# Selective-scan kernel with a hand-written step schedule: the last quarter of the first output product moved three steps earlier, with the copies that follow it

## The chip, the cores and the metric

The kernel runs on one core of a Trainium2 chip. The metric is the device time of one execution in microseconds (us), taken as the median of several executions.

## The reference

The program is a macaron block on an input of 4 sequences x 2048 tokens x 512 channels, in float32: a gated feed-forward layer, a selective-scan mixer and the same feed-forward layer again, each behind a layer norm and with a residual. The change touches the mixer alone. Cut to what matters, with 1024 inner channels and 16 states per channel:

```python
xz = x_in @ W_in                       # 512 -> 2 x 1024
x, z = split(xz)
x = silu(depthwise_conv4(x) + conv_b)
Bm, Cm = split(x @ W_x)                # 16 + 16 per token
delta = softplus(x @ W_dt + b_dt)
h = exp(delta * A) * h + delta * Bm * x     # scan over time, 16 states
y = (h * Cm).sum(states) + x * D
out = (y * silu(z)) @ W_out + residual      # 1024 -> 512
```

## The kernel before

The mixer works in chunks of 256 tokens, 8 chunks to a sequence, 32 in all; chunk 0 of a sequence starts from a zero state. Channels lie on the partitions, in ND = 8 blocks of 128. The 16 states of a block are taken in four groups of four, so a chunk has NU = 32 steps of four states. All five engines walk the same list of steps; one pass over it is called a body here, body c being the one that scans chunk c. There is no scheduler. For each unit of side work a list (`OUT_AT`, `RES_AT`, `EVAC_AT`, `GATE_AT`, ...) says at which step each engine issues it. A number of NU or more means that the unit of chunk c is issued in body c+1, at that number less 32; a negative one that it belongs to a body before. Engines run their own instructions in order and meet at semaphores.

In step n of a body:

- GpSimd multiplies B by delta*u for two steps at a time (L977) and, some steps later, half of the scanned states by C (L995).
- ScalarE computes the decays exp(delta*A) for the four states into PSUM (L1193), two for the first half and two for the second half of the step. Three PSUM banks hold them, so ScalarE can be at most some one and a half steps ahead of VectorE; before it refills a bank it keeps the last state (L1137, L1117). Behind the first half it issues the side work RELU (L1100, L1101), the first tap of the convolution (`first_tap`, L1037) and the copies of y (L1048, L1054). Behind the second half come `copy_z`, `copy_out` (L1080), `residual` (L1075), exp, log and, at steps 5, 13, 21 and 29, two silus between two table loads (L1223, L1228).
- VectorE runs four scans (L1276), one or two products with C (L1289, L1298), the other taps of the convolution (L1254) and, at steps 2, 6, 10, ..., the gating y*silu(z) of one block (L1262).
- TensorE issues, in this order within a step: parts of the output product (L1406), the products with W_dt (L1396, steps 0, 4, 8, ...), the gate half of W_in (L1378, steps 1, 5, 9, ...), the input half of W_in (L1367, steps 3, 7, 11, ...), and the transposing sums of the states that the others have left, those of step n-4 (`mx_hp` or `mx_hx`) and of step n-3 (`mx_hc`), all L1426. At steps 1, 5, 9, ... it turns y back (L1454).

The output product of a chunk has two halves of 128 tokens (j = 0, 1), and each half four parts of two blocks. All eight parts accumulate in one PSUM bank, `ps_c`. Half 0 starts when `residual(c, 0)` has put the residual into the bank; its last part takes blocks 6 and 7 and needs the gating of block 7. Then `copy_out(c, 0)` takes the bank, `residual(c, 1)` refills it for half 1, and `copy_out(c, 1)` takes it again. `out_product` waits on `s_g`, the count of gated blocks. The gating of block 7 stands at step NU + 6 of its chunk, that is at step 6 of the next body:

```python
YG_AT = [NG * b + NG + 6 for b in range(ND)]
pe.wait_ge(s_g, ND * c + (bs[-1] + 1))      # in out_product
```

The input product at step 7 feeds the first tap on ScalarE at step 8, behind which the second pair of decays of step 8 is queued. In the sums of step n-3, the first group of a block waits until the block two before it has been gated, as both use one bank; TensorE meets this in steps 3, 7, 11, ...

Of the kernel before, what the change touches and what calls it, by code (L numbers as in the profile page):

```python
# [17 lines left out]
ACT = mybir.ActivationFunctionType  # L18
# [6 lines left out]
ND = DI // P  # L25
# [13 lines left out]
NG = DS // SG  # L39
NU = NG * ND  # L40
# [648 lines left out]
def mixer_phase(nc, hT_pad, xs_in, ahead, w_dt, w_out, w_k, mu_r, mu_k, bc_dram, out):  # L689
# [8 lines left out]
    with ExitStack() as ctx:  # L698
        def sb(n, shape):
            return ctx.enter_context(nc.sbuf_tensor(f"mx_{n}", shape, F32))  # L700

        def sem(n):
            return ctx.enter_context(nc.semaphore(f"mx_{n}"))
# [8 lines left out]
        u = sb("u", [P, 2, ND, T])  # L712
# [4 lines left out]
        gy = sb("gy", [P, 2, ND, T])  # L717
# [27 lines left out]
        s_cq = sem("conv_ready")  # L745
        s_u = sem("u_ready")
# [22 lines left out]
        s_zc = sem("z_copied")  # L769
        s_zs = sem("z_silu")  # L770
# [14 lines left out]
        GATE_AT = [NG * b - 11 for b in range(ND)]  # L785
        BC_AT, CLEAR = [-10], -1
        DU_AT = [NG * b - 2 for b in range(ND)]
        SB = 2
        DT_AT = [NG * b - 8 for b in range(ND)]
        U_SILU_AT = [SB * NG * k - NU - 3 for k in range(ND // SB)]  # L790
        Z_SILU_AT = [SB * NG * k - 3 for k in range(ND // SB)]
        YT_AT = [NG * b + NG + 5 for b in range(ND)]
        BACK_AT = [NG * b + NG + 5 for b in range(ND)]
        YG_AT = [NG * b + NG + 6 for b in range(ND)]
        OUT_AT = [NU - 6, NU - 2, NU + 2, NU + 10, NU + 13, NU + 14, NU + 15, NU + 18]
        OUT_PARTS = len(OUT_AT) // TJ
        LAST_OUT_AT = [24, 26]
        RES_AT = [NU - 7, NU + 12]
        EVAC_AT = [NU + 12, NU + 20]
        TAPS, ZCOPY, COPY = 1, 1, 2  # L800
        RELU, EXP, LOG, ADD = 2, 2, 3, 5
        KEEP_LAG, SUMC_LAG, SUM_LAG = 1, 3, 4
# [30 lines left out]
        def due(units, n, i, lag=0):  # L833

            shifts = [s for s in (2, 1, 0, -1) if not isinstance(i, int) or 0 <= i + s <= LAST]
            return [(b, s) for s in shifts for b, at in enumerate(units) if at + lag == n - NU * s]

        def due_before(units, n, lag=0):

            return [(b, c) for c in (1, 0) for b, at in enumerate(units) if at + lag + NU * c == n]  # L840
# [5 lines left out]
        def y_sum(b):  # L846
            return ps_y[b % 2][:, 0:T]
# [181 lines left out]
        def _(act):  # L1029
            A = nc.scalar  # L1030
# [7 lines left out]
                             scale=cw[:, 0, b:b + 1]).then_inc(s_c0, 1)  # L1038

            def silu_u(c, cp, k):  # L1040
                q = u[:, cp, SB * k:SB * (k + 1), :]
                act.wait_ge(s_cq, ND * c + SB * (k + 1))
                A.activation(q, q, ACT.Silu).then_inc(s_u, SB)

            def copy_y(c, b):

# [2 lines left out]

            def skip(c, cp, b):  # L1050

                act.wait_ge(s_u, ND * (c + 1))
                act.wait_ge(s_yt, ND * c + (b + 1))
                A.activation(y_sum(b), u[:, cp, b, :], ACT.Copy, scale=d_sb[:, b:b + 1]).then_inc(s_yd, 1)  # L1054

# [5 lines left out]
                A.activation(gy[:, cp, b, :], m_bank(b)[:, 0:T], ACT.Copy).then_inc(s_zc, 1)  # L1061

            def silu_z(c, cp, k):
                q = gy[:, cp, SB * k:SB * (k + 1), :]
                act.wait_ge(s_zc, ND * c + SB * (k + 1))
                A.activation(q, q, ACT.Silu).then_inc(s_zs, SB)

            def residual(c, j):

# [7 lines left out]
            def copy_out(c, j):  # L1077

                act.wait_ge(s_po, TJ * c + (j + 1))
                A.activation(xo[:, j, :], ps_c[:, :], ACT.Copy).then_inc(s_o, 1)  # L1080
# [8 lines left out]
            def copy_bc(c):  # L1089
                act.wait_ge(s_pb, c + 1)  # L1090
                if not is0(c):
                    act.wait_ge(s_bcd, 16 * c)
                A.activation(bc[:, :], ps_c[0:2 * DS, 0:T], ACT.Copy).then_inc(s_bc, 16)
# [13 lines left out]
            def log(c, b):  # L1107
                act.wait_ge(s_en, ND * c + (b + 1))
                A.activation(en[:, b % 2, :], en[:, b % 2, :], ACT.Ln, bias=1.0).then_inc(s_sp, 1)
# [34 lines left out]
            def prologue():  # L1144
                act.wait_ge(s_wv, 16 * 6)
                A.preload_act_table_set("silu_and_others")
                for n in range(EARLIEST, 0):
# [20 lines left out]
                    for b, c in due_before(DT_AT, n, LOG):  # L1168
                        if b > 0:
                            log(c, b)  # L1170
                    if due_before(Z_SILU_AT, n):
                        A.preload_act_table_set("silu_and_others")
                    for k, c in due_before(U_SILU_AT, n):
                        silu_u(c, c, k)
                    for k, c in due_before(Z_SILU_AT, n):
                        silu_z(c, c, k)
                    if due_before(Z_SILU_AT, n):
                        A.preload_act_table_set("natural_log_exp_and_others")

            def body(i, par, first):  # L1180
                for n in range(NU):
# [3 lines left out]
                    for half in range(2):  # L1185
                        p = 2 * n + half
                        if in_psum(before(p)):
                            keep_psum(i, p)
                        else:
                            bank_scanned(i, p)  # L1190
                        for k in range(SD):
                            s = SG * g + SD * half + k
                            ins = A.activation(ps_da[DA_BANK[p]][:, k, :], dl[:, b % NL, :], ACT.Exp, scale=a_sb[:, b, s:s + 1])  # L1193
                        ins.then_inc(s_da, 1)
                        if half == 0:
                            for bb, s in due(DT_AT, n, i, RELU):
                                relu(i + s, bb)
                            for bb, s in due(IN_AT, n, i, TAPS):
                                first_tap(i + s, (par + s) % 2, bb)
                            for bb, s in due(YT_AT, n, i):  # L1200
                                copy_y(i + s, bb)
                                skip(i + s, (par + s) % 2, bb)
# [8 lines left out]
                    for bb, s in due(BC_AT, n, i, COPY):  # L1211
                        copy_bc(i + s)
                    for j, s in due(EVAC_AT, n, i):
                        copy_out(i + s, j)
                    for j, s in due(RES_AT, n, i):
                        if not (isinstance(i, int) and i + s == LAST):
# [3 lines left out]
                    for bb, s in due(DT_AT, n, i, LOG):  # L1220
                        log(i + s, bb)
                    if due(Z_SILU_AT, n, i):
                        A.preload_act_table_set("silu_and_others")  # L1223
                        for k, s in due(Z_SILU_AT, n, i):
                            silu_z(i + s, (par + s) % 2, k)
                        for k, s in due(U_SILU_AT, n, i):
                            silu_u(i + s, (par + s) % 2, k)
                        A.preload_act_table_set("natural_log_exp_and_others")  # L1228

            def epilogue():  # L1230
                for n in range(NU):
                    if n < KEEP_LAG:
                        keep(LAST, NU + n - KEEP_LAG)
                    for b in due_after(YT_AT, n):
                        copy_y(LAST, b)
                        skip(LAST, LAST % 2, b)
# [116 lines left out]
        def _(pe):  # L1353
# [57 lines left out]
            def last_out_product(j, bs):  # L1411

                if bs[0] == 0:
                    pe.wait_ge(s_rl, ND * (LAST + 1))
                pe.wait_ge(s_g, ND * LAST + (bs[-1] + 1))
                for b in bs:
                    ins = M.matmul(ps_m[j][:, :], gy[:, LAST % 2, b, j * P:(j + 1) * P], w_out_sb[:, b, :],
                                   start=(b == 0), stop=(b == ND - 1), skip_group_check=True)
                if bs[-1] == ND - 1:
                    ins.then_inc(s_po, 1)  # L1420
# [55 lines left out]
            def body(i, par, first):  # L1476
                for n in range(NU):
                    if isinstance(i, int) and i == LAST and n in LAST_OUT_AT:
                        k = LAST_OUT_AT.index(n)
                        for j in range(TJ):  # L1480
                            last_out_product(j, range(2 * k, 2 * k + 2))
                    for part, s in due(OUT_AT, n, i):
                        if isinstance(i, int) and i + s == LAST:
# [86 lines left out]
def program(nc, inp, w_in, conv_w, conv_b, w_x, w_dt, b_dt, w_out, a_mat, d_vec, w_r, w_k, w_v, mu_r, mu_k, out):  # L1570
    xs = nc.dram_tensor("xs_scratch", (BATCH, SEQ, DM), F32).ap()
    x2 = nc.dram_tensor("x2_scratch", (BATCH, SEQ, DM), F32).ap()
    hT_pad = nc.dram_tensor("hT_scratch", (P, NB, BATCH * ROW), F32).ap()
    bc_dram = nc.dram_tensor("bc_scratch", (2 * DS, T), F32).ap()
    with ExitStack() as ctx:
        ahead = Ahead(nc, ctx, w_in, conv_w, conv_b, w_x, b_dt, d_vec, a_mat)
        ffn_phase(nc, "f1", inp, w_r, w_k, w_v, mu_r, mu_k, xs, ahead, hT_pad)
        mixer_phase(nc, hT_pad, xs, ahead, w_dt, w_out, w_k, mu_r, mu_k, bc_dram, x2)
        ffn_phase(nc, "f2", x2, w_r, w_k, w_v, mu_r, mu_k, out, ahead)
# [22 lines left out]
```

## Time and profile before

| | |
|---|---|
| median of 3 executions | 5214.08 us (5213.57 to 5218.16) |
| the profiled execution | 5218.16 us |
| its span, from first to last instruction | 5216.4 us |
| mean granted TensorE clock | 0.970 |
| busy: PE, DVE, ACT, POOL | 90%, 88%, 75%, 74% |

PE is TensorE, PEld its weight loads, DVE VectorE, ACT ScalarE and POOL GpSimd. In a row of a timeline stand the start in us, the duration in us, the engine, the line, the operation, the tiles written and read, the shape, the count of instructions merged into the row, and in brackets how long the engine sat idle before it and what released it. Instructions of one engine overlap a little, so a row's start to the next row's start is what it takes in a queue that is full. The bodies of the mixer fill the stretch from 714 to 4570 us. An ordinary one takes some 122 us; the first of a sequence some 116.

### The profile page before, as it was taken

What the parts mean: (1) busy time and instruction counts of PE and PEld (TensorE: products, weight loads), DVE (VectorE), ACT (ScalarE), POOL (GpSimd) and SP (SyncE); (2) the same over time, 40 slices, a digit from 0 to 9 for tenths busy, and PEclk for the clock granted to TensorE, in tenths of its full rate; (3) what the DMA queues carried; (4) which work ended last, traced back from release to release, by engine and by line L of the source; (5) the groups of instructions that cost most, each with busy time, mean ns of one, the idle gap of its engine ahead of it and who ended that gap; (6) DMA issues with size and microseconds to landing.
All of it is one profiled execution on the core that took longest, in us unless ns stands there. A gap on an engine that the chain in (4) does not pass through costs nothing. (4 is left out here: it accounts for less than half of the span.)

```text
span 5216.4 us, 79788 instructions
## 1 busy us (share of the span) xinstructions
PE 4712.5 (90%) x23936; PEld 3785.9 (73%) x23936; DVE 4591.1 (88%) x7668; ACT 3935.3 (75%) x9848; POOL 3878.5 (74%) x1637
## 2 busy tenths in 40 slices
PE   8999989989988988899889898889989998879999
PEld 6777767777776767777677777677777776668887
DVE  6777669999999999999999999999999999977775
ACT  5556568888888888888888888888888888844443
POOL 1111059999999999999999999999999999931110
PEclk9999999999999999999999999999999999989999
DMA  3222231111111111111111111111111111111111
GB/s 83 92 78 81 101 110 46 45 46 47 54 56 54 50 46 46 46 46 46 49 51 50 46 48 56 55 53 49 46 46 45 46 46 45 66 54 55 65 57 41
DMA packets 137378, 291.90 MB, mean 56 GB/s; under 512 B 23280, under 2 KB 40688, under 8 KB 136944
## 3 DMA queue, kind: packets, MB, share of 16 engines
q1 hardware_dynamic: 136944, 286.75, 16.4%
q8 instruction: 195, 3.19, 0.2%
q14 instruction: 239, 1.96, 0.1%
HBM read 218.53 MB, written 68.18 MB: 55 GB/s over the span
## 5 line engine op out<-in xcount | busy, mean ns | idle before, releaser
L977 POOL TENSOR_TENSOR mx_dbu<-mx_bs,mx_du 128x2048 f32<-128x2048 f32 (+1 forms) x513 | 2324.0, 4530 | 139.5 <-DVE mx_hp L1276 138.8
L1193 ACT ACTIVATE mx_ps_da<-mx_dl,mx_a 128x256 f32<-128x256 f32 x4096 | 1777.2, 465 | 79.3 <-DVE mx_hp L1276 41.4
L1276 DVE TENSOR_TENSOR_SCAN mx_ps_da<-mx_ps_da,mx_hst,mx_dbu 128x256 f32<-128x256 f32 x2016 | 1405.7, 737 | 153.1 <-ACT mx_ps_da L1193 151.2
L1276 DVE TENSOR_TENSOR_SCAN mx_hp<-mx_ps_da,mx_hst,mx_dbu 128x256 f32<-128x256 f32 x1568 | 1146.8, 731 | 15.2 <-ACT mx_ps_da L1193 15.2
L995 POOL TENSOR_TENSOR mx_hp<-mx_hp,mx_cs 128x1024 f32<-128x1024 f32 (+1 forms) x512 | 1068.6, 2094 | 1.4 <-ACT mx_hst L1117 1.4
L1396 PE MATMUL mx_ps_m<-mx_u,mx_w_dt 128*128 128x256 f32 x4096 | 932.8, 381 | 3.5 <-issue 3.5
L1378 PE MATMUL mx_ps_m<-mx_hT,mx_w_in 128*128 128x256 f32 x2048 | 579.5, 432 | 311.6 <-DVE mx_u L1254 311.4
L1396 PEld LDWEIGHTS mx_ps_m<-mx_u,mx_w_dt 128*128 128x128 f32 x4096 | 764.4, 192 | 97.1 <-issue 4.2
L1378 PEld LDWEIGHTS mx_ps_m<-mx_hT,mx_w_in 128*128 128x128 f32 x2048 | 408.1, 208 | 429.6 <-DVE mx_u L1254 361.5
L1289 DVE TENSOR_TENSOR mx_hc<-mx_ps_da,mx_cs 128x512 f32<-128x512 f32 x1024 | 683.1, 667 | 0.4 <-issue 0.2
L1426 PE MATMUL mx_ps_y<-mx_ident,mx_hc 128*128 128x128 f32 x4096 | 635.2, 279 | 50.3 <-DVE mx_gy L1262 50.3
L1426 PEld LDWEIGHTS mx_ps_y<-mx_ident,mx_hp 128*128 128x128 f32 x3584 | 451.4, 144 | 274.8 <-POOL mx_hp L995 108.8
L1426 PE MATMUL mx_ps_y<-mx_ident,mx_hp 128*128 128x128 f32 x3584 | 554.5, 278 | 79.0 <-POOL mx_hp L995 79.0
L247 POOL TENSOR_TENSOR f_rstd<-f_ve,f_half 128x4 f32<-128x4 f32 x48 | 48.4, 1008 | 682.8 <-DVE f_ve L414 682.8
L1426 PEld LDWEIGHTS mx_ps_y<-mx_ident,mx_hc 128*128 128x128 f32 x4096 | 493.0, 145 | 64.4 <-DVE mx_gy L1262 33.2
L1367 PE MATMUL mx_ps_m<-mx_hT,mx_w_in 128*128 128x259 f32 x2048 | 503.3, 389 | 5.2 <-PEq L60 3.2
L1137 ACT ACTIVATE mx_hst<-mx_ps_da 128x2 f32<-128x2 f32 x1022 | 172.0, 168 | 417.6 <-DVE mx_hc L1289 413.3
L1406 PE MATMUL mx_ps_c<-mx_w_out,mx_gy 128*128 128x512 f32 x992 | 467.8, 594 | 0.0
L1367 PEld LDWEIGHTS mx_ps_m<-mx_hT,mx_w_in 128*128 128x128 f32 x2048 | 379.5, 194 | 73.9 <-issue 17.7
L1254 DVE SCALAR_TENSOR_TENSOR mx_u<-mx_ps_m,mx_cw,mx_u 128x256 f32<-128x256 f32 x768 | 355.2, 463 | 31.2 <-ACT mx_u L1037 30.5
L253 POOL TENSOR_TENSOR mx_w_in<-f_xhT 128x2048 f32<-128x2048 f32 x30 | 110.1, 3669 | 324.7 <-ACT f_xhT L303 324.7
L1406 PEld LDWEIGHTS mx_ps_c<-mx_w_out,mx_gy 128*128 128x128 f32 x992 | 171.0, 193 | 118.6 <-issue 118.6
(128 smaller groups left out, 7632.6 us busy)
## 6 DMA issues: line engine op xcount, KB each, us to landing
mx_bs<-bc_scratch SPq DMA_DIRECT2D x128, 512.0 KB, 4.6
mx_cs<-bc_scratch SPq DMA_DIRECT2D x128, 512.0 KB, 3.7
mx_hT<-hT_scratch SPq DMA_DIRECT2D x32, 518.0 KB, 4.1
hT_scratch<-f_h2T SPq DMA_DIRECT2D x16, 1024.0 KB, 8.9
mx_xo<-xs_scratch SPq DMA_DIRECT2D x32, 512.0 KB, 3.7
x_scratch<-mx_xo SPq DMA_DIRECT2D x32, 512.0 KB, 2.9
f_x<-in_L_attn_inp SPq DMA_DIRECT2D x12, 1024.0 KB, 6.5
xs_scratch<-f_x SPq DMA_DIRECT2D x12, 1024.0 KB, 4.3
```

Of the source, the lines that this page charges most:

```text
L977: G.tensor_tensor(dbu[:, n % NM:n % NM + k].rearrange("p n s t -> p (n s) t"), bs[:, g:g + k].rearrange("p n s t -> p (n s) t"), bcast(du[ ...
L995: G.tensor_tensor(h, h, cs[:, g:g + k, SD:SG, :], ALU.mult).then_inc(s_pr, k - 1 + step_to(n))
L1137: A.activation(hst[:, b, SG * g:SG * g + SD], ps_da[DA_BANK[p]][:, :, T - 1], ACT.Copy).then_inc(s_kd, 1)
L1193: ins = A.activation(ps_da[DA_BANK[p]][:, k, :], dl[:, b % NL, :], ACT.Exp, scale=a_sb[:, b, s:s + 1])
L1254: V.scalar_tensor_tensor(out=q, in0=in_bank(b)[:, step:step + T], scalar=cw[:, step, b:b + 1], in1=q, op0=ALU.mult, op1=ALU.add).then_inc( ...
L1276: ins = V.tensor_tensor_scan(da if in_psum(p) else hp[:, n % NH, k, :], da, dbu[:, n % NM, s, :], 0.0 if first else hst[:, b, SG * g + s:S ...
L1289: V.tensor_tensor(hc[:, n % NC, :, :], ps_da[DA_BANK[2 * n]][:, :, :], cs[:, g, 0:SD, :], ALU.mult).then_inc(s_m2, 1)
L1367: ins = M.matmul(in_bank(b)[:, 0:TH], w_in_sb[:, f, b * P:(b + 1) * P], hT[cp][:, f, :], start=(f == 0), stop=(f == NB - 1))
L1378: ins = M.matmul(m_bank(b)[:, 0:T], w_in_sb[:, f, DI + b * P:DI + (b + 1) * P], hT[cp][:, f, PAD_L:PAD_L + T], start=(f == 0), stop=(f == ...
L1396: ins = M.matmul(m_bank(b)[:, 0:T], w_dt_sb[:, k, b * P:(b + 1) * P], u[:, cp, k, :], start=(k == 0), stop=(k == ND - 1))
L1406: ins = M.matmul(ps_c[:, :], gy[:, cp, b, j * P:(j + 1) * P], w_out_sb[:, b, :], start=False, stop=(b == ND - 1), skip_group_check=True)
L1426: ins = M.matmul(y_sum(b)[:, j * P:(j + 1) * P], pair[:, k, j * P:(j + 1) * P], ident[:, :], is_transpose=True, start=(first and k == 0 an ...
```

## The change

In the lists, the last part of half 0 of the output product goes from step 10 of the next body to step 7, and the first part of half 1 from step 13 to step 11. `copy_out(c, 0)` and `residual(c, 1)` go from step 12 to step 9. The other parts and the second copy stay. The wait in `skip`, which needs the silu of u for its block, asks for the pair of blocks that holds its own and no longer for all eight. The constant SB = 2 is written as 2, which changes no instruction.

```diff
@@ -785,18 +785,17 @@
-        SB = 2
         DT_AT = [NG * b - 8 for b in range(ND)]
-        U_SILU_AT = [SB * NG * k - NU - 3 for k in range(ND // SB)]
-        Z_SILU_AT = [SB * NG * k - 3 for k in range(ND // SB)]
+        U_SILU_AT = [2 * NG * k - NU - 3 for k in range(ND // 2)]
+        Z_SILU_AT = [2 * NG * k - 3 for k in range(ND // 2)]
...
-        OUT_AT = [NU - 6, NU - 2, NU + 2, NU + 10, NU + 13, NU + 14, NU + 15, NU + 18]
+        OUT_AT = [NU - 6, NU - 2, NU + 2, NU + 7, NU + 11, NU + 14, NU + 15, NU + 18]
...
-        RES_AT = [NU - 7, NU + 12]
-        EVAC_AT = [NU + 12, NU + 20]
+        RES_AT = [NU - 7, NU + 9]
+        EVAC_AT = [NU + 9, NU + 20]
@@ -1038,9 +1037,9 @@
             def silu_u(c, cp, k):
-                q = u[:, cp, SB * k:SB * (k + 1), :]
-                act.wait_ge(s_cq, ND * c + SB * (k + 1))
-                A.activation(q, q, ACT.Silu).then_inc(s_u, SB)
+                q = u[:, cp, 2 * k:2 * k + 2, :]
+                act.wait_ge(s_cq, ND * c + (2 * k + 2))
+                A.activation(q, q, ACT.Silu).then_inc(s_u, 2)
@@ -1049,7 +1048,7 @@
             def skip(c, cp, b):
-                act.wait_ge(s_u, ND * (c + 1))
+                act.wait_ge(s_u, ND * c + 2 * (b // 2) + 2)
                 act.wait_ge(s_yt, ND * c + (b + 1))
@@ -1061,9 +1060,9 @@
             def silu_z(c, cp, k):
-                q = gy[:, cp, SB * k:SB * (k + 1), :]
-                act.wait_ge(s_zc, ND * c + SB * (k + 1))
-                A.activation(q, q, ACT.Silu).then_inc(s_zs, SB)
+                q = gy[:, cp, 2 * k:2 * k + 2, :]
+                act.wait_ge(s_zc, ND * c + (2 * k + 2))
+                A.activation(q, q, ACT.Silu).then_inc(s_zs, 2)
```

## Rows read from the trace of the kernel before

**Rows 1.** The page's busy time, share of the span and instruction count by engine.

```profile
PE 4712.5 (90%) x23936; PEld 3785.9 (73%) x23936; DVE 4591.1 (88%) x7668; ACT 3935.3 (75%) x9848; POOL 3878.5 (74%) x1637
```

**Rows 2.** The waits of DVE, ACT and PE, 1000 to 4500 us: total, times, longest.

```profile
DVE mx_ps_da L1276 <- ACT mx_ps_da L1193: 162.1, 117, 2.8
...
ACT mx_u L1037 <- PE mx_ps_m L1367: 65.6, 54, 1.6
...
PE mx_ps_y L1426 <- DVE mx_gy L1262: 46.8, 53, 1.1
```

**Rows 3.** The timeline of DVE: stalls of steps 14 and 30, two rows each.

```profile
1006.56 1.40 DVE L1276 TENSOR_TENSOR_SCAN mx_ps_da<-mx_ps_da,mx_hst,mx_dbu 128x256 f32<-128x256 f32 x2 [2.27 <-ACT mx_ps_da L1193]
1008.18 0.75 DVE L1276 TENSOR_TENSOR_SCAN mx_hp<-mx_ps_da,mx_hst,mx_dbu 128x256 f32<-128x256 f32 x1 [0.23 <-ACT mx_ps_da L1193]
...
2040.94 1.40 DVE L1276 TENSOR_TENSOR_SCAN mx_ps_da<-mx_ps_da,mx_hst,mx_dbu 128x256 f32<-128x256 f32 x2 [1.36 <-ACT mx_ps_da L1193]
2042.66 0.75 DVE L1276 TENSOR_TENSOR_SCAN mx_hp<-mx_ps_da,mx_hst,mx_dbu 128x256 f32<-128x256 f32 x1 [0.32 <-ACT mx_ps_da L1193]
...
2102.41 1.40 DVE L1276 TENSOR_TENSOR_SCAN mx_ps_da<-mx_ps_da,mx_hst,mx_dbu 128x256 f32<-128x256 f32 x2 [2.18 <-ACT mx_ps_da L1193]
2104.14 0.75 DVE L1276 TENSOR_TENSOR_SCAN mx_hp<-mx_ps_da,mx_hst,mx_dbu 128x256 f32<-128x256 f32 x1 [0.32 <-ACT mx_ps_da L1193]
...
4417.92 1.40 DVE L1276 TENSOR_TENSOR_SCAN mx_ps_da<-mx_ps_da,mx_hst,mx_dbu 128x256 f32<-128x256 f32 x2 [1.83 <-ACT mx_ps_da L1193]
4419.55 0.75 DVE L1276 TENSOR_TENSOR_SCAN mx_hp<-mx_ps_da,mx_hst,mx_dbu 128x256 f32<-128x256 f32 x1 [0.23 <-ACT mx_ps_da L1193]
```

**Rows 4.** The timeline of PE in the body that starts at 2048 us, steps 6 to 10.

```profile
2071.38 0.60 PE L1426 MATMUL mx_ps_y<-mx_ident,mx_hc 128*128 128x128 f32 x4
2071.97 2.02 PE L1367 MATMUL mx_ps_m<-mx_hT,mx_w_in 128*128 128x259 f32 x8
...
2075.52 0.66 PE L1426 MATMUL mx_ps_y<-mx_ident,mx_hc 128*128 128x128 f32 x4 [1.09 <-DVE mx_gy L1262]
...
2082.95 3.48 PE L1378 MATMUL mx_ps_m<-mx_hT,mx_w_in 128*128 128x256 f32 x8 [2.44 <-DVE mx_u L1254]
...
2087.55 1.88 PE L1406 MATMUL mx_ps_c<-mx_w_out,mx_gy 128*128 128x512 f32 x4
2089.27 0.60 PE L1426 MATMUL mx_ps_y<-mx_ident,mx_hp 128*128 128x128 f32 x4
```

**Rows 5.** The timeline of DVE in the same body: the gating of step 6 and the third scan of step 8.

```profile
2074.99 0.40 DVE L1262 TENSOR_TENSOR mx_gy<-mx_ps_y,mx_gy 128x256 f32<-128x256 f32 x1
...
2079.77 0.72 DVE L1276 TENSOR_TENSOR_SCAN mx_hp<-mx_ps_da,mx_hst,mx_dbu 128x256 f32<-128x256 f32 x1
```

**Rows 6.** The timeline of ACT in the same body, steps 8, 10 and 12.

```profile
2076.67 0.55 ACT L1037 ACTIVATE mx_u<-mx_ps_m,mx_cb,mx_cw 128x256 f32<-128x256 f32 x1
...
2078.15 0.87 ACT L1193 ACTIVATE mx_ps_da<-mx_dl,mx_a 128x256 f32<-128x256 f32 x2
...
2085.45 0.17 ACT L1137 ACTIVATE mx_hst<-mx_ps_da 128x2 f32<-128x2 f32 x1 [1.18 <-DVE mx_hc L1289]
...
2092.10 0.56 ACT L1037 ACTIVATE mx_u<-mx_ps_m,mx_cb,mx_cw 128x256 f32<-128x256 f32 x1 [1.21 <-PE mx_ps_m L1367]
...
2092.76 0.87 ACT L1193 ACTIVATE mx_ps_da<-mx_dl,mx_a 128x256 f32<-128x256 f32 x2
...
2093.67 0.57 ACT L1080 ACTIVATE mx_xo<-mx_ps_c 128x512 f32<-128x512 f32 x1
...
2094.88 0.86 ACT L1193 ACTIVATE mx_ps_da<-mx_dl,mx_a 128x256 f32<-128x256 f32 x2
```

**Rows 7.** Stretches of the same body: busy us (and count) of PE, PEld, DVE, ACT, POOL; clock.

```profile
2079.00:2083.00 4.00, 1.56 (x12) 1.19 (x11) 4.00 (x9) 3.16 (x11) 4.00 (x1) 1.00 0.00 0
2083.00:2086.00 3.00, 3.00 (x8) 2.44 (x9) 3.00 (x6) 1.79 (x6) 3.00 (x3) 0.55 0.01 3
```

## The prediction

> **What bounds the kernel now.** I read the page first, for the engines' shares, then the waits of each engine over the middle of the mixer, then the timelines of one ordinary body. The shares alone don't decide: PE shows the most busy time, but its matmuls overlap. DVE is the most loaded of the elementwise engines with 88% of a span that includes two feed-forward phases [rows 1]. The waits show what an ordinary body is: DVE waits for almost nothing but the decays of ACT [rows 2]. ACT has spare time and is held back by its three banks; so DVE sets the pace, and it loses time only where ACT falls behind. The timeline of DVE shows where that is: in the step after each pair of silus, when ACT has spent its lead on two table loads. Two of the four stalls of a body matter here. After step 29 (seen in step 30) DVE stands 1.36 + 0.32 = 1.68 us. After step 13 (seen in step 14) it stands 2.18 + 0.32 = 2.50 us, or 2.06 us in some bodies [rows 3]. Of the 30 bodies 1 to 30, 19 are of the longer kind and 11 of the shorter; the first of the one and the last of the other stand in the rows.
>
> The difference between step 14 and step 30 has its cause on ACT. Just ahead of the silus of step 13 it does the two wide copies of step 12, which take from 2093.67 to 2094.88, 1.21 us, before the decays of step 13 can start. It also came late to step 12: the first tap waited 1.21 us for an input product [rows 6].
>
> The second thing to see is how far PE runs ahead. In step 7 it does the input product, then the sums, and there waits 1.09 us for the gating of block 7 [rows 4]; VectorE begins that gating, which stands in step 6 of every engine's list, at 2074.99 [rows 5]. 53 such waits are found in the window, 46.8 us in all, none of them over 1.1 us [rows 2]. PE is thus ready for step 7 three and a half us before the gating is done, and fills that time with the input product.
>
> **The change part by part.** *Last part of half 0, step 10 to step 7.* It stands ahead of the input product of step 7 and needs that same gating. The wait is not new, but what is queued behind it is: the input product, both sums, then the W_dt product. PE is free at about 2071.97 and the gating lets it go at 2075.52, so the idle time grows from 1.09 to about 3.5 us in one piece, and the input product, which ran in that time, runs after it. The parts that the move issues: one output part takes 1.72 us in a full queue (2087.55 to 2089.27), the input product 2.02 us [rows 4]. So it ends at 2075.52 + 1.72 + 2.02 = 2079.26 instead of 2073.99.
>
> Who waits for it is the first tap of step 8 on ACT, which now starts at 2076.67. Its delay is 2.59 us. Behind the tap stand the keep and the second decays of step 8. From a tap that waited to its decays ACT took 0.66 us (2092.10 to 2092.76), and the decays 0.87 us [rows 6]. They are then ready at 2079.26 + 0.66 + 0.87 = 2080.79. DVE takes them at 2079.77 today, without a wait [rows 5]. The stall is 1.0 us: most of the delay is covered by ACT's wait for a bank ahead of 2078.15 and by its lead, and 1.0 is what is left over.
>
> *The clock behind the longer idle time.* After 2.44 us of idle PE the gate product of step 9 took 3.48 us, and the granted clock was 0.55 in 2083 to 2086 us, against 1.00 in the four us before [rows 4, 7]; the input product, of about the same size, takes 2.02. The lower level is half of the 2.4 GHz, so that fall cost 1.5 us. An idle stretch of 3.5 us in step 7 should bring it too, and there the output part and the input product are what it hits. Bounds: 0, if it doesn't fall or falls before the work comes, and 1.5 us by that row. I take 1.2, as the idle stretch is longer than the one that already brings a fall. The Trainium skill (TensorE: Matmul & The Clock Gate, "What's actually happening") says that an idle TensorE goes to 1.2 GHz and a busy one to 2.4; the trace agrees with both levels. With this, a body loses 1.0 + 1.2 = 2.2 us.
>
> The input product of step 7 exists in bodies 1 to 30. Seven of them (the first of a sequence and the one after it) are spaced otherwise, with PE nearer to DVE; I count these without the fall. The cost is 23 x 2.2 + 7 x 1.0 = 58 us.
>
> *Later steps of PE.* Part 3 is gone from step 10, where it stood between the sums. The idle time ahead of the gate product of step 9 (2.44 us) shrinks, since the W_dt product ends later, and with it goes the fall there. First part of half 1, step 13 to 11: 1.72 us more ahead of the input product of step 11, but 1.72 us less in step 10, so that product doesn't come later by this. It needs the residual from ACT's step 9, some two steps earlier. I cost these at nothing. If they were not covered, the tap of step 12 would wait another 1.7 us.
>
> *The two copies on ACT, step 12 to step 9.* They bring 1.21 us of work ahead of step 10, where ACT waits 1.18 us for a bank [rows 6]; that wait hides them. If the cover is gone, 1.2 us per body. What they leave is step 12, and the stall in step 14 should become that of step 30, which has no such copies ahead of it: from 2.50 to 1.68 us in 19 bodies and from 2.06 to 1.68 in 11, and once more in body 31 [rows 3]. That is 19 x 0.82 + 11 x 0.38 + 0.8 = 20.6 us. Bounds: nothing, and the whole 1.21 us x 31 = 37 us. Taken: 20.
>
> *The wait in skip.* ACT itself has issued all silus of that chunk a body earlier, so neither count is ever waited for: 0. No DMA is moved; the store of the output waits for the second copy, which stays, and the next clearing of the bank likewise.
>
> Sum: +58 - 20 = +38 us. On the profiled execution that is 5218.16 + 38 = 5256. That execution is the slowest of three, 4.1 us over the median; against the median I say 5214.1 + 38 = 5252 us.
>
> **The rivals.** *The clock doesn't fall (or falls beside the work).* The cost is then 30 x 1.0 = 30 us and the net +10: 5224 us. For it speaks that the stall of step 14 has two sizes, so a fall at step 9 doesn't come in each body; against it, that the new idle stretch is over an us longer.
>
> *The input product isn't held up: faster.* If PE took the input product, for which nothing is missing, ahead of the waiting output part, the tap would come at its old time and only the gain would be left: 5214 - 20 = 5194 us. The point that decides is the tap of step 8: up to about 1.6 us of delay it costs nothing (2.6 less the 1.0 that shows). Against it: in today's step 7 the W_dt product behind the waiting sum does not overtake it, and the tap of step 12 waits for a product that stands behind others [rows 4, 6]. The Trainium skill (TensorE: Matmul & The Clock Gate, "Part 2: What happens when you issue a matmul") has weight loads pulled ahead of running matmuls, while matmuls keep program order; by that, the trace agrees, this rival falls.
>
> *No gain at step 14, and a price at step 10.* If step 14's excess comes from the late tap rather than the copies, or the copies push ACT behind in steps 9 and 10 after the stall has used up its lead, the net is +58 to +75 us (30 x (1.0 + 1.5)): 5272 to 5289. For it speaks that 1.18 us of wait is just about the 1.21 us put there.
>
> *The moves change nothing that is on the path.* Then 5214. ACT's lead covers 1.6 of 2.6 us, so this needs PE to be later than it is in today's trace.
>
> **How the numbers follow.** Forecast with the fall: 0.59. Without a fall: 0.14, half of it within the bound of "same". Faster: 0.12. Higher cost: 0.11. Nothing: 0.04. A difference of under 0.2% (10 us) can't be told from none here. Slower: 0.59 + 0.11 + 0.07 = 0.77; same: 0.07 + 0.04 = 0.11; faster: 0.12. The likeliest case alone reaches from 5235 (a fall that costs 0.6 on average) to 5270. The range goes to 5205, which leaves the faster case out, and to 5289, the top of the higher one.
>
> **What would show it.** Right: in the profile after, PE sits idle some 3.5 us ahead of the output part in step 7, released by the gating (L1406 <- `mx_gy`), a wait that this line does not have now; the waits of `mx_u` L1037 for L1367 grow from 65.6 us by 2 us or so for each body; a fifth stall of DVE of 1 to 2.5 us appears in step 8; the stall in step 14 falls to about 1.7; the long gate product of step 9 is gone. Wrong: no stall in step 8 (the faster case), or a stall of 1.0 in it with the clock at 1.00 throughout (5224), or a step 14 that stays at 2.5 (the higher case). The forecast is also wrong if the delays of DVE change which engine is late at steps 21 and 29.

## The result and the profile after

The changed kernel takes 5294.85 us (median; 5293.89 to 5295.66), against 5214.74 us before: a ratio of 1.0152, 95% interval 1.0135 to 1.0170, or 80 us more. Forecast were 38 us more, and the range ended at 5289. The span of its profiled execution is 5292.2 us, 75.8 us above that of before. All its lines from L1037 on carry a number lower by one.

The waits between 1000 and 4500 us, of DVE, ACT and PE (total, times, longest):

```profile
DVE mx_ps_da L1275 <- ACT mx_ps_da L1192: 138.3, 114, 1.7
DVE mx_hp L1275 <- ACT mx_ps_da L1192: 106.0, 85, 4.0
...
ACT mx_u L1036 <- PE mx_ps_m L1366: 166.0, 59, 5.6
...
PE mx_ps_c L1405 <- DVE mx_gy L1261: 86.7, 28, 3.5
...
PE mx_ps_y L1425 <- DVE mx_gy L1261: 18.6, 25, 0.8
```

Read from the bottom up, they are the chain of the forecast. The output product now has a wait on the gating, 28 times and up to 3.5 us, where before only the sums waited for it, for 1.1 us at most [rows 2]. The first tap's wait for the input product went from 65.6 to 166.0 us. The scans into `mx_hp` (the third and fourth of a step) wait 106.0 us for decays now; before they waited 17.5 us, as this line of before says:

```profile
DVE mx_hp L1276 <- ACT mx_ps_da L1193: 17.5, 59, 0.4
```

That is 88 us more over 28 bodies, 3.2 us in each. The scans into `mx_ps_da`, where most of the stall of step 14 is, went from 162.1 [rows 2] to 138.3 us.

The body that starts at 2195 us, first PE in steps 6 to 8, then ACT, then the one stall of DVE in step 8:

```profile
2218.32 0.60 PE L1425 MATMUL mx_ps_y<-mx_ident,mx_hc 128*128 128x128 f32 x4
2222.34 3.78 PE L1405 MATMUL mx_ps_c<-mx_w_out,mx_gy 128*128 128x512 f32 x4 [3.43 <-DVE mx_gy L1261]
2225.92 2.66 PE L1366 MATMUL mx_ps_m<-mx_hT,mx_w_in 128*128 128x259 f32 x8
2228.41 0.60 PE L1425 MATMUL mx_ps_y<-mx_ident,mx_hp 128*128 128x128 f32 x4
```

```profile
2228.62 0.56 ACT L1036 ACTIVATE mx_u<-mx_ps_m,mx_cb,mx_cw 128x256 f32<-128x256 f32 x1 [4.99 <-PE mx_ps_m L1366]
2229.08 0.16 ACT L1136 ACTIVATE mx_hst<-mx_ps_da 128x2 f32<-128x2 f32 x1
2229.27 0.87 ACT L1192 ACTIVATE mx_ps_da<-mx_dl,mx_a 128x256 f32<-128x256 f32 x2
```

```profile
2230.18 0.75 DVE L1275 TENSOR_TENSOR_SCAN mx_hp<-mx_ps_da,mx_hst,mx_dbu 128x256 f32<-128x256 f32 x1 [3.42 <-ACT mx_ps_da L1192]
```

The idle time, 3.43 us, is the one forecast. What differs is what follows it: the output part needs 3.58 us to the start of the input product, not 1.72, and the input product 2.66 us, not 2.02 [rows 4]. In the body ahead of it (from 2071 us) PE's output part and input product read:

```profile
2098.26 3.39 PE L1405 MATMUL mx_ps_c<-mx_w_out,mx_gy 128*128 128x512 f32 x4 [3.45 <-DVE mx_gy L1261]
2101.48 1.92 PE L1366 MATMUL mx_ps_m<-mx_hT,mx_w_in 128*128 128x259 f32 x8
```

with this stall of DVE behind them:

```profile
2105.01 0.75 DVE L1275 TENSOR_TENSOR_SCAN mx_hp<-mx_ps_da,mx_hst,mx_dbu 128x256 f32<-128x256 f32 x1 [2.33 <-ACT mx_ps_da L1192]
```

The granted clock (the column behind the five engines) of stretches of both bodies, the long one first:

```profile
2220.80:2227.50 6.70, 5.16 (x8) 2.81 (x9) 5.96 (x10) 2.80 (x9) 4.05 (x3) 0.51 0.01 2
2227.60:2231.00 3.40, 3.40 (x21) 3.04 (x20) 0.82 (x2) 2.35 (x8) 3.40 (x3) 1.00 0.00 0
2097.90:2101.20 3.30, 2.94 (x4) 1.39 (x5) 3.30 (x6) 1.65 (x6) 0.97 (x2) 0.51 0.00 0
2101.30:2105.00 3.70, 3.70 (x22) 3.12 (x21) 1.38 (x3) 1.52 (x5) 3.47 (x1) 1.00 0.00 0
```

Call it a fall when the granted clock goes from its upper level (2.4 GHz) to its lower one (1.2 GHz), and a low stretch what follows until it rises again. In the body from 2071 us the low stretch lasts 3.4 us and leaves the input product alone, and the stall is 2.33 us. In the body from 2195 us it lasts 6.8 us, covers the output part whole and about half of the input product, and the stall is 3.42 us. Of bodies 1 to 30, 8 have a short low stretch in step 7 and 22 a long one.

A row of before shows a fall of the short kind [rows 7], and the 60 low stretches in the middle of the mixer (960 to 4500 us) all lasted 3.4 us. In the same window after, 35 last 3.4 us and 22 last 6.8. But long ones are not new. The trace of before has one in the mixer's last body, behind 3.69 us of idle time of PE:

```profile
4508.77 0.66 PE L1426 MATMUL mx_ps_y<-mx_ident,mx_hp 128*128 128x128 f32 x4 [3.69 <-POOL mx_hp L995]
...
4510.30:4517.00 6.70, 5.67 (x17) 4.69 (x17) 6.70 (x13) 4.97 (x16) 6.00 (x3) 0.50 0.00 0
```

Step 14 came out as forecast. The stall is that of step 30 in each ordinary body:

```profile
2126.86 1.40 DVE L1275 TENSOR_TENSOR_SCAN mx_ps_da<-mx_ps_da,mx_hst,mx_dbu 128x256 f32<-128x256 f32 x2 [1.36 <-ACT mx_ps_da L1192]
2128.59 0.75 DVE L1275 TENSOR_TENSOR_SCAN mx_hp<-mx_ps_da,mx_hst,mx_dbu 128x256 f32<-128x256 f32 x1 [0.33 <-ACT mx_ps_da L1192]
```

1.36 + 0.33 = 1.69 us instead of 2.50 or 2.06 [rows 3]. Over bodies 1 to 30 DVE's idle time is now 3.21 us a body in step 8 (2.32 to 3.99), where it was none, and 1.73 instead of 2.38 us in step 14; steps 6, 22 and 30 are unchanged. 30 x 3.21 = 96 us lost and 30 x 0.65 = 20 us gained make 76 us. The mixer itself takes 80 us longer: step 8 grew by 3.32 us a body, a little more than its recorded stall, which is another 3 us. That the spans differ by only 75.8 us has to do with the stretch ahead of the mixer, which was 3.2 us shorter in the profiled execution of after.

### The profile page after: what moved, and what is told of

It is laid out like the page before. It is cut to its first block and busy times, and to the rows that moved or that the text cites. A ratio compares the mean times of both kernels' runs of the same rounds, so it can differ in the third digit from the quotient of the medians.

```text
span 5292.2 us, 79790 instructions
## 1 busy us (share of the span) xinstructions
PE 4723.0 (89%) x23936; PEld 3774.3 (71%) x23936; DVE 4592.8 (87%) x7668; ACT 3937.5 (74%) x9848; POOL 3879.9 (73%) x1637
## 5 line engine op out<-in xcount | busy, mean ns | idle before, releaser
L1377 PE MATMUL mx_ps_m<-mx_hT,mx_w_in 128*128 128x256 f32 x2048 | 541.9, 410 | 309.0 <-DVE mx_u L1253 309.0
L1405 PE MATMUL mx_ps_c<-mx_w_out,mx_gy 128*128 128x512 f32 x992 | 523.6, 654 | 93.4 <-DVE mx_gy L1261 93.4
L1405 PEld LDWEIGHTS mx_ps_c<-mx_w_out,mx_gy 128*128 128x128 f32 x992 | 185.6, 209 | 237.3 <-issue 135.9
```

Source lines behind the costliest of these rows:

```text
L1377: ins = M.matmul(m_bank(b)[:, 0:T], w_in_sb[:, f, DI + b * P:DI + (b + 1) * P], hT[cp][:, f, PAD_L:PAD_L + T], start=(f == 0), stop=(f == ...
L1405: ins = M.matmul(ps_c[:, :], gy[:, cp, b, j * P:(j + 1) * P], w_out_sb[:, b, :], start=False, stop=(b == ND - 1), skip_group_check=True)
```

## The experiments

Eight kernels were run. Times are medians; the kernel before stood at 5216.12 us in the runs of the first four and at 5218.43 us in those of the others.

### What stands behind the wait

**The part one step later.** Against the changed kernel:

```diff
-        OUT_AT = [NU - 6, NU - 2, NU + 2, NU + 7, NU + 11, ...
+        OUT_AT = [NU - 6, NU - 2, NU + 2, NU + 8, NU + 11, ...
```

> The changed kernel with the last part of half 0 at step 8 instead of 7, so that in TensorE's queue it stands behind the input product and the sums of step 7, not ahead of them; everything else as changed. Theory A (what stands behind the waiting part is what costs): the wait on the gating is then the old one of about 1 us, no stall in step 8, only the gain of the copies stays (step 14 at 1.69 us): 5214.7 - 20 = 5195 us. Rival B (the earlier copies on ScalarE, or output work in these steps as such, cost the time): little changes against the changed kernel, 5280 to 5295 us.

Measured: 5198.89 us, ratio to before 0.9967 (0.9955 to 0.9979). That is 96 us under the changed kernel, and faster than the kernel before. PE in steps 7 and 8 of the body that starts at 2161 us:

```profile
2184.76 2.02 PE L1366 MATMUL mx_ps_m<-mx_hT,mx_w_in 128*128 128x259 f32 x8
2186.62 0.60 PE L1425 MATMUL mx_ps_y<-mx_ident,mx_hp 128*128 128x128 f32 x4
2188.30 0.65 PE L1425 MATMUL mx_ps_y<-mx_ident,mx_hc 128*128 128x128 f32 x4 [1.09 <-DVE mx_gy L1261]
2188.79 1.88 PE L1405 MATMUL mx_ps_c<-mx_w_out,mx_gy 128*128 128x512 f32 x4
```

The output part starts only 0.5 us after the gating lets PE go. But the input product has run in the time that PE would have stood, and the wait is the old one of 1.09 us. DVE has no stall in step 8. Rival B is out.

**The part in step 7, the input product ahead of it.** Against the changed kernel:

```diff
+                    if n == 7:
+                        for b, s in due(IN_AT, n, i):
+                            input_product(i + s, (par + s) % 2, b)
                     for part, s in due(OUT_AT, n, i):
...
-                    for b, s in due(IN_AT, n, i):
-                        input_product(i + s, (par + s) % 2, b)
+                    if n != 7:
+                        for b, s in due(IN_AT, n, i):
+                            input_product(i + s, (par + s) % 2, b)
```

> The changed kernel with one exchange: in step 7 TensorE issues the input product ahead of the output part; the part stays in step 7 and still waits for the same gating, with the two sums behind it. Theory A: the first tap of step 8 comes at its old time (28.6 us into the body), no stall in step 8 to speak of, 5190 to 5205 us. Rival C (the wait of the output part by itself costs, through whatever is next in TensorE's queue): 5250 us or more, with VectorE or ScalarE waiting for the sums instead.

Measured: 5196.04 us, ratio 0.9963 (0.9949 to 0.9976). The part still waits for the gating, 27 times and 37.7 us in the same window, and both sums and the W_dt product now stand behind it:

```profile
2188.16 2.02 PE L1366 MATMUL mx_ps_m<-mx_hT,mx_w_in 128*128 128x259 f32 x8
2191.63 1.98 PE L1405 MATMUL mx_ps_c<-mx_w_out,mx_gy 128*128 128x512 f32 x4 [1.45 <-DVE mx_gy L1261]
2193.45 0.60 PE L1425 MATMUL mx_ps_y<-mx_ident,mx_hp 128*128 128x128 f32 x4
```

Those come two us later, and DVE's waits for the sums are 0.8 us in the whole window. So neither the wait as such nor its place in step 7 costs time; the one product behind it does. Rival C is out.

**The part alone.** Against the kernel before:

```diff
-        OUT_AT = [NU - 6, NU - 2, NU + 2, NU + 10, NU + 13, ...
+        OUT_AT = [NU - 6, NU - 2, NU + 2, NU + 7, NU + 13, ...
```

> The kernel before with the last part of half 0 moved from step 10 to 7 and nothing else (the copies stay in step 12, the first part of half 1 in step 13, the wait in skip as it was). Theory A: the whole stall of step 8 is there, 3.2 us x 30 = 96 us; the stall of step 14 becomes 2.06 us in every body, as the tap of step 12 is no longer late (a gain of 19 x 0.44 = 8 us): 5214.7 + 88 = 5303 us. Rival B: the copies are what costs, so 5215 to 5235 us.

Measured: 5320.47 us, ratio 1.0198 (1.0183 to 1.0214). The direction and the order of size are those of theory A; it is 17 us more than I expected. The stall of step 8 is 3.47 us a body here and not 3.21, and with what stands around the stall the step is 3.58 us longer than before, where I had put 3.2 (11 us in 30 bodies). Between 960 and 4500 us, 27 low stretches lasted 6.8 us, not 22 as in the changed kernel. The stalls of steps 14 and 22 are each some 0.07 us over what I had put (4 us), and the kernel before stood 1.4 us higher in these runs. The longest stall of the body that starts at 2084 us:

```profile
2119.81 0.75 DVE L1276 TENSOR_TENSOR_SCAN mx_hp<-mx_ps_da,mx_hst,mx_dbu 128x256 f32<-128x256 f32 x1 [3.94 <-ACT mx_ps_da L1193]
```

### What the clock has in it

**The idle time filled.** Against the changed kernel, extra products ahead of the waiting part, whose result the input product overwrites:

```diff
+                    if n == 7 and not is0(i):
+                        for b, s in due(IN_AT, n, i):
+                            pe.wait_ge(s_rl, ND * (i + s - 1) + b)
+                            for _ in range(7):
+                                M.matmul(in_bank(b)[:, 0:T], w_dt_sb[:, 0, 0:P], u[:, par, 0, :],
+                                         start=True, stop=True)
                     for part, s in due(OUT_AT, n, i):
```

> The changed kernel with seven extra products (about 3 us of work whose result is overwritten) in TensorE's queue ahead of the output part of step 7, so that the stretch in which TensorE sat idle is filled; nothing else is changed and the wait on the gating stays. Theory A with the clock as the larger part: the granted clock stays at 1.00 there, the input product ends about 31.1 us into the body instead of 32.5 to 34.1, the stall of step 8 falls from 3.2 to about 1.0 us a body: 5294.9 - 30 x 2.2 = 5229 us. Rival D (the lateness is all queue and wait, the clock has little to do with it): within 10 us of the changed kernel, 5285 to 5305 us.

Measured: 5236.64 us, ratio to before 1.0040 (1.0024 to 1.0055): 58 us less than the changed kernel, for more work. PE in the body that starts at 2179 us, then DVE's stall in step 8, then the clock of that stretch:

```profile
2203.15 3.29 PE L1485 MATMUL mx_ps_m<-mx_u,mx_w_dt 128*128 128x256 f32 x14
2206.62 1.99 PE L1405 MATMUL mx_ps_c<-mx_w_out,mx_gy 128*128 128x512 f32 x4 [0.18 <-DVE mx_gy L1261]
2208.44 1.92 PE L1366 MATMUL mx_ps_m<-mx_hT,mx_w_in 128*128 128x259 f32 x8
```

```profile
2211.96 0.75 DVE L1275 TENSOR_TENSOR_SCAN mx_hp<-mx_ps_da,mx_hst,mx_dbu 128x256 f32<-128x256 f32 x1 [0.92 <-ACT mx_ps_da L1192]
```

```profile
2206.00:2212.00 6.00, 5.82 (x28) 4.07 (x27) 5.08 (x10) 3.48 (x12) 3.39 (x3) 1.00 0.00 0
```

The wait ends when it ended before, and the part and the product take 3.7 us together at the higher level. What is left of the stall is 0.92 us in each of the 23 ordinary bodies: this is the price of the queue alone. It was forecast as 1.0. The same bodies stall 3.25 us on average in the changed kernel, so the clock's share is 2.3 us. The seven others (the first of a sequence and the one after it) are dearer: bodies 1, 9 and 24 had a fall that slowed the extra products themselves, and stalls of 3.3 to 3.6 us; bodies 8, 16, 17 and 25 stall 1.4 to 1.5 us. With them the mean is 1.24 us, for which the median is 7 us above what I expected. Rival D is out.

**Half of it filled.** The same with `range(3)`:

> The changed kernel with three extra products instead of seven in TensorE's queue ahead of the output part of step 7, so that some 2.2 us of idle time are left of 3.5. Theory (the fall of the clock is what the idle time costs beyond 1 us, and comes by its length): falls in a part of the bodies only and shorter low stretches, so a stall in step 8 between 0.9 and 3 us that differs from body to body, 1.5 to 2.3 on average: 5255 us, between 5240 and 5270. Rival (any idle stretch of 2 us or more brings the full price): 5285 to 5295 us.

Measured: 5237.52 us, ratio 1.0035 (1.0022 to 1.0048), just under the range that I gave. With 1.9 to 2.0 us of idle time left, 20 of the 23 ordinary bodies have no fall there, and a stall of 0.93 us; three have a fall and a stall of 2.6 us. The seven others stall 0.93 to 1.8 us. Of such a body, the one that starts at 2299 us, PE, DVE's stall and the clock:

```profile
2326.79 3.63 PE L1405 MATMUL mx_ps_c<-mx_w_out,mx_gy 128*128 128x512 f32 x4 [1.90 <-DVE mx_gy L1261]
```

```profile
2333.84 0.75 DVE L1275 TENSOR_TENSOR_SCAN mx_hp<-mx_ps_da,mx_hst,mx_dbu 128x256 f32<-128x256 f32 x1 [2.63 <-ACT mx_ps_da L1192]
```

```profile
2326.00:2330.00 4.00, 3.21 (x4) 1.36 (x5) 4.00 (x8) 2.08 (x6) 1.66 (x2) 0.62 0.00 0
```

So the price comes with the fall and not with the idle time as such: the same idle time costs 0.93 us without a fall and 2.6 us with one. That part of the theory stands, and the rival (5285 to 5295 us) is out. The size was missed: the stall is 1.22 us on average and not 1.5 to 2.3, as falls came in fewer bodies than I had put.

### Where the gain is from

**The copies alone, one step earlier.** Against the kernel before (the part stays in step 10):

```diff
-        RES_AT = [NU - 7, NU + 12]
-        EVAC_AT = [NU + 12, NU + 20]
+        RES_AT = [NU - 7, NU + 11]
+        EVAC_AT = [NU + 11, NU + 20]
```

> The kernel before with the copies alone moved, from step 12 to 11 (the part stays in step 10, so step 11 is the first they can have without waiting for it). The input product of step 11 stays late in the bodies in which the clock falls at step 9. Theory (the two copies make the excess of step 14): 1.69 us there in every body, 5216 - 20 = 5196 us. Rival (late tap): 2.1 us or so in the 19 bodies with the late tap, 1.69 in the 11 others, some 5204 us.

Measured: 5201.24 us, ratio 0.9966 (0.9952 to 0.9980). The stalls of step 14, in the body that starts at 2041 us, where the gate product of step 9 took 3.57 us and the tap of step 12 was as late as before:

```profile
2094.87 1.40 DVE L1276 TENSOR_TENSOR_SCAN mx_ps_da<-mx_ps_da,mx_hst,mx_dbu 128x256 f32<-128x256 f32 x2 [1.37 <-ACT mx_ps_da L1193]
2096.59 0.75 DVE L1276 TENSOR_TENSOR_SCAN mx_hp<-mx_ps_da,mx_hst,mx_dbu 128x256 f32<-128x256 f32 x1 [0.33 <-ACT mx_ps_da L1193]
```

It is 1.70 us in every ordinary body, with a late tap and without. The time alone would not have decided, as it lies between the 5196 us of the theory and the 5204 us of the rival (the kernel before stood 2 us higher in these runs); the stalls do, and they are the theory's.

**The part to step 8, the copies left where they were.** Against the kernel before:

```diff
-        OUT_AT = [NU - 6, NU - 2, NU + 2, NU + 10, NU + 13, ...
+        OUT_AT = [NU - 6, NU - 2, NU + 2, NU + 8, NU + 13, ...
```

> The kernel before with the last part of half 0 at step 8 instead of 10, the copies still in step 12 and the first part of half 1 in step 13. Theory: it shortens TensorE's idle time ahead of the gate product of step 9, so the clock doesn't fall there and the tap of step 12 comes in time; the copies stay ahead of the silus. The stall of step 14 is then 2.06 us in every body (now 2.50 in most), 5216 - 19 x 0.44 = 5208 us. Rival (the late tap alone makes the excess of step 14, the copies none): 1.69 us in every body, 5196 us as with the copies moved.

Measured: 5212.43 us, ratio 0.9989 (0.9980 to 0.9998). That is 6 us less than before, where I had put 8. The fall at the gate product of step 9 is gone (the product takes 2.0 us or less in every body), and step 14 costs 2.08 us in the ordinary bodies. In the body that starts at 2046 us:

```profile
2099.60 1.40 DVE L1276 TENSOR_TENSOR_SCAN mx_ps_da<-mx_ps_da,mx_hst,mx_dbu 128x256 f32<-128x256 f32 x2 [1.75 <-ACT mx_ps_da L1193]
2101.33 0.75 DVE L1276 TENSOR_TENSOR_SCAN mx_hp<-mx_ps_da,mx_hst,mx_dbu 128x256 f32<-128x256 f32 x1 [0.33 <-ACT mx_ps_da L1193]
```

The two runs together: the copies cost 0.38 us where the tap is in time and 0.8 us where it is late, and the late tap costs nothing where the copies are gone.

**The wait in skip.** Against the kernel before:

```diff
-                act.wait_ge(s_u, ND * (c + 1))
+                act.wait_ge(s_u, ND * c + 2 * (b // 2) + 2)
```

> The kernel before with nothing but the wait in skip relaxed from all eight blocks to the pair of its own. Theory: ScalarE has issued these silus itself a body earlier, so nothing is waited for in either form: within 0.1% of the kernel before. Rival: the wait held something back after all, and part of the 0.3% that the part at step 8 brings is from it: 5200 to 5210 us against 5216.

Measured: 5220.30 us, ratio 1.0003 (0.9994 to 1.0012). Nothing, as expected.

## Why the prediction was wrong

The way was right and each step was found in the profile, but one term of the sum was mis-sized, and by as much as the whole net that I forecast.

- **The wait and what is behind it.** Right. The idle time was forecast as 3.5 us and is 3.43 and 3.45 in the two bodies shown; the exchange of the two products in step 7 takes the whole price away.
- **1.0 us of stall by the queue.** Right: 0.92 us in the ordinary bodies with the clock kept up.
- **1.2 us for the clock, bounds 0 and 1.5.** This is the step that failed. In the 23 ordinary bodies it measured 3.25 - 0.92 = 2.3 us on average, above my upper bound. I had read the price of a fall from one row, the gate product that took 3.48 us instead of 2.0 [rows 4], and used it as the bound for every fall. It holds for a short low stretch: the 7 of these bodies with 3.4 us at the lower level stall 2.44 us, and 2.44 - 0.92 = 1.5 us is that row's price. The other 16 were at the lower level for 6.8 us and stall 3.61 us, a price of 2.7 us. At half the clock a low stretch can cost up to half its own length, 1.7 us for the short kind and 3.4 us for the long one, if it is full of work that somebody waits for. The stall is 3.25 us and not 2.2, which makes 24 us; 19 of them are from the length of the low stretches, the rest from 1.2 taken where a short one cost 1.5. The trace of before had a long one (4510 us, above), which the prediction does not use.
- **Seven bodies without a fall.** Wrong as well, in the same term: they fell too and stall 3.05 us on average, not 1.0, which makes 14 us. The queue alone costs more there as well, 1.4 to 1.5 us in four of them. The trace of before spoke against this count. Bodies 1, 8, 17 and 25, four of the seven, had a fall in step 7 already; it cost nothing then, as the first tap had time to spare. Of body 1, before:

```profile
853.81 0.66 PE L1426 MATMUL mx_ps_y<-mx_ident,mx_hp 128*128 128x128 f32 x4 [2.43 <-POOL mx_hp L995]
...
854.97 3.37 PE L1367 MATMUL mx_ps_m<-mx_hT,mx_w_in 128*128 128x259 f32 x8
```

- **The sum.** 24 + 14 = 38 us are what was missing in the stalls, 96 against 58 us. They are nearly all of the 42 us by which the medians' difference (80) exceeds the forecast (38).
- **The gain of 20 us at step 14.** Right in size, 30 x 0.65 = 20 us, and in its cause, the copies. My reading that they explain the whole difference to step 30 holds, with the addition that a part of their price (0.42 of 0.8 us) only shows while the tap is late.
- **The copies in step 9, the part in step 11, the wait in skip: nothing.** Right. After the stall DVE waits for nothing until step 14.
- **The rivals.** The faster one failed as said: the output part holds up the product. The one without a fall did not come, but it is what the filled kernel shows: I put it at 5224 us, and it came at 5237 with the few falls that it still has. The higher one came nearest, with 5289 us at its top, for the wrong reason: there was a gain at step 14 and no price at step 10, and the extra price was in the clock.

## What to carry to other kernels

When a unit of work is moved ahead on an in-order engine, look up what it waits for and what is queued behind it: here three steps back was too far by one, and the same unit behind the one product that another engine needs costs nothing. A wait on TensorE that grows can bring a fall of the clock as a second price. Its bound is not the loss in the one row in which a fall was seen: here it was half of the longest low stretch in the trace, as far as work that another engine waits for lies in it. Of a bundle of small moves each can have its own sign: the copies alone give 0.34%, the part alone costs 2.0%.

The fastest kernels of this study are the changed one with the part in step 8 (5198.89 us) and with the input product first (5196.04 us); they don't differ by more than can be measured, from each other or from the copies alone (5201.24 us), and all three beat both given kernels.

## What the runs showed of the hardware that was not expected

Low stretches of TensorE's clock came in two lengths in the middle of the mixer, 3.4 us and 6.8 us. Before, all 60 lasted 3.4 us; one of them came with an idle stretch of 3.5 us of PE (2661 us), the others with none above 2.5. In step 7 of the changed kernel, 22 of 30 lasted 6.8 us, although the output part and half of the input product ran in the one shown (eight matmuls in 5.2 of 6.7 us). The length of the idle stretch alone does not say which kind comes: in the 23 ordinary bodies it was 3.2 to 3.5 us each time, and the low stretch was short in 7 and long in 16. What decides it stays open.

Nor does a given idle stretch bring a fall each time. The product or part behind it was slowed

- in 17 of the 26 bodies where the gate product of step 9 stood behind 2.0 to 2.5 us of idle time, in the kernel before (2.4 to 3.7 us instead of 2.0);
- in three of the 23 ordinary bodies where the output part stood behind 1.9 to 2.0 us, in the half filled kernel (3.3 to 3.6 us instead of 2.0);
- in all 23 ordinary bodies where the output part stood behind 3.2 to 3.5 us, in the changed kernel (3.4 to 3.8 us).
